# Queries staged through DRAM by halves in the layout of their reader, one read back, and two reordered producers in a fused attention and experts layer

### What is the reference?

```python
def attn(hidden_states, ...):
    q, k, v = proj(Wq, bq), proj(Wk, bk), proj(Wv, bv)
    attn = jnp.einsum('bhld,bhrd->bhlr', q, k) * scale
    dist = jnp.clip(arange(L)[None, :] - arange(L)[:, None], -LEFT, RIGHT) + LEFT
    rel = jnp.einsum('bhld,lrd->bhlr', q, dist_emb[dist]) * scale
    attn = softmax(attn + rel, axis=-1)
    out = jnp.einsum('bhlr,bhrd->bhld', attn, v)
    return out.transpose(0, 2, 1, 3).reshape(B, L, H) @ Wo.T + bo
def ffn(x):
    logits = x @ gate_w.T
    sel, rw = argmax(logits, -1), sigmoid(max(logits, -1))
    for e in range(8):
        xs = x * (rw * (sel == e))[:, None]
        out = out + (xs @ w_up[e].T) * silu(xs @ w_gate[e].T) @ w_down[e].T
    return out
x = x + attn(layernorm(x), ...)
x = x + ffn(layernorm(x))
```

### What does the change do?

The store of QP to `turned_q` becomes eight DMAs of 128 KB: four when the first half of QP is written, four when the second is; `turned_q` takes R's layout, 8 KB in a row for each partition, and R is loaded by one DMA. The second norm's rows are turned in bank BA instead of BC, and so wait for the first half of QD only. GpSimd cuts the query part of QK before the rest, and PE and ACT take the queries some chunks earlier. Half of the keys' selection (bank BC) moves ahead of `experts` on PE, and ACT copies that half first.

```diff
--- before.py
+++ after.py
@@ -320,12 +320,10 @@
                     if (due := last.count(NCH, NCH)) is not None:
                         sp.wait_ge(s_sc_full, due)
                         apart(sp, nxt)
-                    sp.wait_ge(s_qpd[nxt.par], nxt.half(16, 16))
+                    sp.wait_ge(s_qpd[nxt.par], nxt.half(128, 128))
                     apart(sp, nxt)
-                    for a in range(4):
-                        sp.dma_start(R[nxt.par][32 * a:32 * a + 32, :, :, :, :].rearrange(
-                            "p j g q a -> p j (g q a)"),
-                            turned_q[nxt.par, a].rearrange("(j p) x -> p j x", j=4)).then_inc(s_r[nxt.par], 16)
+                    sp.dma_start(R[nxt.par][:, :, :, :, :].rearrange("p j g q a -> p (j g q a)"),
+                                 turned_q[nxt.par]).then_inc(s_r[nxt.par], 16)
                 if cur.there():
                     sp.wait_ge(s_m16, cur.count(2, 2))
                     apart(sp, cur)
@@ -346,14 +344,18 @@
                                  Y[late.par][:, :, :]).then_inc(s_y[late.par], 16)
                 nxt2 = Batch(trip, u + 2)
                 if nxt2.there():
-                    if (due := nxt2.by(-2).half(64, 64)) is not None:
+                    if (due := nxt2.by(-2).half(16, 16)) is not None:
                         sp.wait_ge(s_r[nxt2.par], due)
                         apart(sp, nxt2)
-                    sp.wait_ge(s_qp, nxt2.count(2, 2))
-                    apart(sp, nxt2)
-                    sp.dma_start(turned_q[nxt2.par].rearrange("a p x -> p a x"),
-                                 QP[:, :, :].rearrange("p a x -> p (a x)")[:, 0:4 * NG * L].rearrange(
-                                     "p (a x) -> p a x", a=4)).then_inc(s_qpd[nxt2.par], 16)
+                    for half in range(2):
+                        sp.wait_ge(s_qp, nxt2.count(2, half + 1))
+                        apart(sp, nxt2)
+                        x = slice(2 * L * half, 2 * L * half + 2 * L)
+                        for a in range(4):
+                            sp.dma_start(turned_q[nxt2.par, 32 * a:32 * a + 32, :].rearrange(
+                                "p (j x) -> j p x", j=4)[:, :, x],
+                                QP[:, :, :].rearrange("p a x -> p (a x)")[:, NG * L * a:NG * L * a + NG * L][:, x]
+                                ).then_inc(s_qpd[nxt2.par], 16)
 
             run(sp, step_all)
             for par in range(2):
@@ -403,7 +405,7 @@
                     warm_up("max_chunk", bt)
                 if n == 0:
                     pe.wait_ge(s_z[bt.par], bt.half(64, 64))
-                    pe.wait_ge(s_r[bt.par], bt.half(64, 64))
+                    pe.wait_ge(s_r[bt.par], bt.half(16, 16))
                     pe.wait_ge(s_k4, bt.count(2, 2))
                     pe.wait_ge(s_kf, bt.count(1, 1))
                     if bt.fixed and bt.b == 0:
@@ -433,23 +435,26 @@
             def keys_far(bt):
                 if not bt.there():
                     return
-                pe.wait_ge(s_qk16, bt.count(2, 2))
+                pe.wait_ge(s_qk16, bt.count(4, 4))
                 if (due := bt.by(-3).count(1, 1)) is not None:
                     pe.wait_ge(s_eid, due)
                 if (due := bt.by(-1).count(1, 1)) is not None:
                     pe.wait_ge(s_kf, due)
                 select(BB, 1, slice(2 * L, NQK), range(NG), s_self_full)
 
-            def keys(bt):
-                if not bt.there():
-                    return
-                warm_up("keys", bt)
-                pe.wait_ge(s_qk16, bt.count(2, 2))
-                pe.wait_ge(s_qd, bt.count(2, 2))
-                if (due := bt.by(-1).count(2, 1)) is not None:
-                    pe.wait_ge(s_m16, due)
-                select(BA, 1, slice(L, 2 * L), (0, 1), s_selk_full)
-                select(BC, 1, slice(L, 2 * L), (2, 3), s_selk_full)
+            def keys(bt, half):
+
+                if not bt.there():
+                    return
+                if half == 1:
+                    warm_up("keys", bt)
+                    pe.wait_ge(s_qk16, bt.count(4, 4))
+                    pe.wait_ge(s_qd, bt.count(2, 2))
+                    select(BC, 1, slice(L, 2 * L), (2, 3), s_selk_full)
+                else:
+                    if (due := bt.by(-1).count(2, 1)) is not None:
+                        pe.wait_ge(s_m16, due)
+                    select(BA, 1, slice(L, 2 * L), (0, 1), s_selk_full)
 
             def pv(bt, half):
 
@@ -551,11 +556,9 @@
                     return
                 warm_up("x2_turn", bt)
                 pe.wait_ge(s_x2n, bt.count(2, 2))
-                if (due := bt.by(3).count(2, 2)) is not None:
+                if (due := bt.by(3).count(2, 1)) is not None:
                     pe.wait_ge(s_qd, due)
-                if (due := bt.by(2).count(1, 1)) is not None:
-                    pe.wait_ge(s_v, due)
-                turn(BC, lambda s, t: X2N[:, s, t, :], s_x2t_full)
+                turn(BA, lambda s, t: X2N[:, s, t, :], s_x2t_full)
 
             def queries(bt, half):
                 if not bt.there():
@@ -563,13 +566,12 @@
                 if half == 0:
                     warm_up("queries", bt)
                 if half == 0:
-                    pe.wait_ge(s_qk16, bt.count(2, 2))
+                    pe.wait_ge(s_qk16, bt.count(4, 2))
+                    pe.wait_ge(s_qk, bt.count(3, 3))
                     select(BA, 0, slice(0, L), (0, 1), s_selq_full)
                 else:
                     if (due := bt.by(-1).count(1, 1)) is not None:
                         pe.wait_ge(s_v, due)
-                    if (due := bt.by(-4).count(1, 1)) is not None:
-                        pe.wait_ge(s_x2t, due)
                     select(BC, 0, slice(0, L), (2, 3), s_selq_full)
 
             def logits(bt):
@@ -632,10 +634,11 @@
                 score_chunk(m1, 14)
                 max_chunk(i0, 15)
                 score_chunk(m1, 15)
+                keys(i1, 1)
                 experts(m2)
                 max_turn(i0)
                 pv(m1, 0)
-                keys(i1)
+                keys(i1, 0)
                 keys_far(i1)
                 pv(m1, 1)
                 values(i1)
@@ -663,11 +666,11 @@
                 score_chunk(i0, 7)
                 max_chunk(i1, 9)
                 score_chunk(i0, 8)
+                queries(i2, 0)
+                queries(i2, 1)
                 score_chunk(i0, 9)
                 max_chunk(i1, 10)
                 score_chunk(i0, 10)
-                queries(i2, 0)
-                queries(i2, 1)
                 max_chunk(i1, 11)
                 score_chunk(i0, 11)
                 score_chunk(i0, 12)
@@ -703,8 +706,8 @@
                     return
                 if (due := bt.by(-2).count(NCH, NCH)) is not None:
                     act.wait_ge(s_sc_full, due)
-                for half, bank in enumerate((BA, BC)):
-                    act.wait_ge(s_selk_full, bt.count(2, half + 1))
+                for half, bank in ((1, BC), (0, BA)):
+                    act.wait_ge(s_selk_full, bt.count(2, 2 - half))
                     copy(K4[bt.par][:, 2 * half:2 * half + 2, :],
                          bank[:, :].rearrange("p (g l) -> p g l", g=2), ACT.Identity,
                          bias=KB[:, 0:1]).then_inc(s_k4, 1)
@@ -726,7 +729,7 @@
                         act.wait_ge(s_zero, 1)
                     if (due := bt.by(-1).half(64, 64)) is not None:
                         act.wait_ge(s_z[1 - bt.par], due)
-                    if (due := bt.by(-1).half(16, 16)) is not None:
+                    if (due := bt.by(-1).half(128, 128)) is not None:
                         act.wait_ge(s_qpd[1 - bt.par], due)
                 act.wait_ge(s_selq_full, bt.count(2, half + 1))
                 copy(QP[:, :, 2 * L * half:2 * L * half + 2 * L].rearrange("p a (x z) -> p a x z", z=4)[:, :, :, 0],
@@ -766,7 +769,7 @@
                 if (due := bt.by(-1).count(2, 2)) is not None:
                     act.wait_ge(s_xm, due)
                 act.wait_ge(s_x2t_full, bt.count(1, 1))
-                copy(X2T[:, :, :], turned(BC), ACT.Copy).then_inc(s_x2t, 1)
+                copy(X2T[:, :, :], turned(BA), ACT.Copy).then_inc(s_x2t, 1)
 
             def turned_h(bt):
                 if not bt.there():
@@ -779,7 +782,7 @@
             def qk(bt):
                 if not bt.there():
                     return
-                if (due := bt.by(-1).count(2, 2)) is not None:
+                if (due := bt.by(-1).count(4, 4)) is not None:
                     act.wait_ge(s_qk16, due)
                 act.wait_ge(s_qk_full, bt.count(1, 1))
                 for kind in range(2):
@@ -1323,14 +1326,16 @@
             def qk(bt):
                 if not bt.there():
                     return
-                pool.wait_ge(s_qk, bt.count(3, 3))
+                pool.wait_ge(s_qk, bt.count(3, 1))
                 if (due := bt.by(-1).count(2, 2)) is not None:
```

(6 more changed lines are left out.)

### Where does the old version spend its time?

The page is one execution under the profiler, slowest core; times in us unless marked ns, Lnnn a source line. Parts: engine busy times, 40 slices in busy tenths (PEclk is TensorE's granted clock), DMA queues, the critical chain, the costliest instruction groups (busy, mean ns, idle before and its releaser), DMA issues.

```text
span 542.8 us, 19461 instructions
## 1 busy us (share of the span) xinstructions
PE 464.3 (86%) x8190; PEld 387.6 (71%) x8190; DVE 397.0 (73%) x1036; ACT 283.1 (52%) x530; POOL 149.9 (28%) x248
## 2 busy tenths in 40 slices
PE   5677987898897988888888989898988888888787
PEld 2345767788795978687787869696978787777545
DVE  6436547688777887878788878888887878795653
ACT  1324464657283755747483828384756657345210
POOL 3402202233242314142332424241314141213110
PEclk8778998899899899999999999999999999999999
DMA  6154352252506061423426260707061523300000
GB/s 173 58 127 131 68 147 51 101 97 94 115 31 177 2 178 31 144 64 106 103 92 118 74 134 12 197 2 196 14 181 28 158 42 123 75 17 8 11 11 11
DMA packets 38967, 47.51 MB, mean 88 GB/s; under 512 B 7392, under 2 KB 20064, under 8 KB 38880
## 3 DMA queue, kind: packets, MB, share of 16 engines
q1 hardware_dynamic: 35808, 42.07, 29.3%
q10 hardware_dynamic: 3072, 4.20, 3.2%
HBM read 23.05 MB, written 18.87 MB: 77 GB/s over the span
## 4 chain that ended last, share of the span: by engine, by line
PE 61%; DMA 12%; issue 9%; DVE 6%; ACT 4%; SPq 4%; POOL 2%; ACTq 1%; DVEq 0%; POOLq 0%
PE SC L388 9%; PE MX L388 9%; PE MX L395 6%; PE PO L467 6%; PE SC L395 6%; DMA Z<-M 6%; DMA turned_q<-QP 6%; PE MX L370 4%; PE BA L374 2%; PE BA L376 2%; PE BA L375 2%; SPq L326 2%; SPq L335 2%; PE BB L374 2%; PE BB L376 2%
## 5 line engine op out<-in xcount | busy, mean ns | idle before, releaser
L1037 DVE TRANSPOSE_TENSOR_REDUCE MXR<-MX 128x16 f32<-128x512 f32 x256 | 177.3, 708 | 73.1 <-PE MX L395 70.6
L697 ACT ACTIVATE PT<-SC 128x512 f32<-128x512 f32 x256 | 145.7, 597 | 80.6 <-PE SC L395 78.8
L388 PE MATMUL MX<-Z,K 128*128 128x128 f16 x832 | 81.7, 221 | 25.1 <-issue 22.7
L388 PE MATMUL SC<-Z,K 128*128 128x128 f16 x832 | 82.0, 222 | 7.8 <-DMA Z<-M 4.5
L388 PEld LDWEIGHTS MX<-Z,K 128*128 128x128 f16 x832 | 54.4, 99 | 30.7 <-issue 24.8
L395 PE MATMUL SC<-R,TZ 128*128 128x64 f16 x1408 | 71.5, 193 | 0.0
L395 PE MATMUL MX<-R,TZ 128*128 128x64 f16 x1408 | 71.2, 193 | 0.0
L467 PE MATMUL PO<-PT,VS 128*32 128x256 f32 x1024 | 61.9, 382 | 2.6 <-DVE OT L987 2.2
L395 PEld LDWEIGHTS SC<-R,TZ 128*128 128x128 f16 x1408 | 59.6, 98 | 0.0
L395 PEld LDWEIGHTS MX<-R,TZ 128*128 128x128 f16 x1408 | 59.3, 98 | 0.0
L388 PEld LDWEIGHTS SC<-Z,K 128*128 128x128 f16 x832 | 51.2, 98 | 10.7 <-DMA Z<-M 6.0
(11 more groups left out here) (133 smaller groups left out, 1016.8 us busy)
## 6 DMA issues: line engine op xcount, KB each, us to landing
turned_q<-QP SPq DMA_DIRECT2D x16, 1024.0 KB, 6.0
R<-turned_q SPq DMA_DIRECT2D x64, 256.0 KB, 4.7
Z<-QD ACTq DMA_DIRECT2D x64, 64.0 KB, 2.4
XF<-in_x SPq DMA_DIRECT2D x16, 128.0 KB, 4.1
XB<-in_x SPq DMA_DIRECT2D x16, 128.0 KB, 3.7
out<-Y SPq DMA_DIRECT2D x16, 128.0 KB, 1.9
Z<-M SPq DMA_DIRECT2D x64, 2.0 KB, 4.8
WF<-in_w_all SPq DMA_DIRECT2D x1, 768.0 KB, 4.4
```

The source lines that it names most:

```text
L388: last = mm(bank[:, P * g:P * g + P], keys_of, Z[bt.par][:, :, g, QR * lb:QR * lb + QR], start=g == 0, stop=g == NG - 1 and not groups, sk ...
L697: copy(PT[bt.par][:, rt, :, QR * lb:QR * lb + QR], SC[n % 2][:, :].rearrange("p (h l) -> p h l", h=NH), ACT.Exp, scale=SCALE).then_inc(s_e ...
L1037: v.tensor_reduce(MXR[:, rt, :].rearrange("p (j g b) -> p g j b", j=4, b=8)[:, :, :, lb], MX[n % 2][:, :].rearrange("p (h l) -> p h l", l= ...
```

### How fast was the old version?

| | |
|---|---|
| median of 3 runs (range) | 544.31 us (542.54 to 545.96) |
| the profiled execution: its own time, its span | 544.58 us, 542.8 us |
| mean granted TensorE clock | 0.969 |
| busy: PE / DVE / ACT / POOL | 464.3 / 397.0 / 283.1 / 149.9 us |
| shares of the chain that ended last: PE / DMA / issue / DVE | 61% / 12% / 9% / 6% |
| turned_q<-QP: issues, size, issue to landing | 16, 1024 KB, 6.0 us |
| R<-turned_q | 64, 256 KB, 4.7 us |
| out<-Y | 16, 128 KB, 1.9 us |
| Z<-M | 64, 2 KB, 4.8 us |

### What did the forecast say?

PE runs almost without pause in steady steps; its waits, two hanging on SyncE's queue, were to shrink. About 1.7 us a step over 14 steps gives 24 us, with 2 us from the first queries 26: 544.3 - 26 = 518 us (503 to 537).

### Faster or slower?

The kernel now needs 27.7% more time.

| | before | changed |
|---|---|---|
| median (range) of 5 runs | 542.54 us (536.86 to 545.96) | 691.32 us (689.76 to 694.86) |
| ratio to before, 95% interval | | 1.277 (1.272 to 1.282) |
| span of the profiled execution | 542.8 us | 693.1 us |
| mean granted TensorE clock | 0.969 | 0.881 |
| turned_q<-QP, first issue to R's first issue, one steady step | 6.0 us | 16.1 us |

What follows compares the result with a forecast made beforehand.

Steps and rivals of the forecast that it cites:

- how long the eight stores take: SyncE's store of QP: eight issues at 0.45 us take 3.6 us, 1.9 us to land, last down about 5.7 us after first issue.
- The way to the other side: Store of QP: 1 KB rows and eight issues make it 3 us longer, 554 us; slower by over 1%: chance 0.08.
- The rival's price: Steady steps: a store 3 us longer lands R later after Y and lengthens each of 14 steps by 0.7 us.
- the 1.0 us a step that TensorE had waited to turn the second norm's rows: PE's path from Y to the first max_chunk: loses the turn's wait for QD's second half, about 1.06 us.
- the 0.4 us it had waited for the experts' numbers: PE, experts' numbers: most of the 0.43 us wait in each of 14 steps goes, half the keys filling it.
- The first sequence's queries: Start of the kernel: these queries start about 2 us sooner, added to the steps' 24 us to make 26 us.
- R as one DMA: SyncE's queue: R costs one issue, so Z<-M goes out 1.35 us sooner; 8 KB rows shorten R's transfer a little.
- The compute part of the forecast: PE's path from Y to first max_chunk shortens about as much as R's; a step gains about 1.7 us, 14 steps 24 us.

### Why was the prediction wrong?

The forecast was 518 us (503 to 537), with 0.85 for faster; the time is 691.3 us, 27.7% slower.

**Main cause: the new stores run on few of the 16 DMA engines, by the rule below on 4.** Writing turned_q in R's layout made the outermost dimension of each store's destination 4 long (j), where it had been the 128 partitions. While the stores ran alone, the mean busy share of the engines was 0.2 and the rate 95 GB/s; the one store of before ran at 0.9 and about 360 GB/s. R's load went out 16.1 us after the store's first issue instead of 6.0 us, and TensorE, which needs R for the first max_chunk of a sequence, stood still 9.4 us in the step instead of 1.8 us, and 124.5 us instead of 22.7 us at this place in the whole span. Two kernels whose stores differ in this dimension alone (eight half stores of 1 KB runs, R by four loads; an unused row after every 32 makes the 4) took 582.3 us with 128 and 723.6 us with 4: 141 us. Runs of 2 KB don't help: four stores of 2 KB runs on an outermost dimension of 4 took the kernel before to 723.7 us. The Trainium skill, "DMA: Bandwidth & Descriptors", the section on the semaphore's increment by 16, says that a DMA is spread over the largest number of engines up to 16 that divides the outermost dimensions of both its sides; here these are 128 and 4, which gives 4. The trace agrees: the busy share and the rate are about a quarter of those before.

**The step that failed: how long the eight stores take.** The prediction put 0.45 us for an issue, the price of one of R's loads, and 1.9 us to land, the time of the 128 KB write of `out`, and had the last store down 5.7 us after the first issue. Both prices came from DMAs whose outermost dimension is a multiple of 16. The sum counted bytes and issues and not the shape of the destination. In fact the issues took 7.55 us and the landing 8.5 us more, 16.1 us in all. By its own terms the sum is 3.6 + 1.9 = 5.5 us and not 5.7, a slip without weight. With 128 rows outermost the same eight stores needed 6.7 us, so the sum was about 1 us short even for a well-shaped store.

**The way to the other side was named, but with the wrong mechanism and size.** It held that 1 KB rows and eight issues would make the store 3 us longer and give 554 us. Eight 1 KB stores of 128 rows in place of the one store did cost: 582.3 us against 550.8 us with the store as before, with R going out 6.7 us after the first issue instead of about 5. These 31 us are a fifth of the loss. The rival's price was wrong too: it gave 3 us of a longer store 0.7 us a step, while here R's load went out 1.7 us later and each step took 2.4 us more (32.3 against 29.9 us), as TensorE waited longer and at a lower granted clock (0.946 against 0.972). The number of DMA engines was named nowhere.

**A cost that wasn't in the sum: the clock.** In the 9 us without work the granted clock fell to 0.50, the 1.2 GHz level, and TensorE kept that level for the first 5.3 us of work, about 2.6 us in that step. PE's busy time grew by 29 us over the span, about a fifth of the loss.

**A second miss: the earlier queries.** The prediction had no term for them. It took as gained the 1.0 us a step that TensorE had waited to turn the second norm's rows, and most of the 0.4 us it had waited for the experts' numbers. Both waits did go. But taking the queries earlier puts ScalarE's four copies of them (together 4 us) ahead of the exponentials of chunk 10, behind which they had stood before, and score_chunk 12 needs these exponentials done to have a free bank. TensorE then waits 1.5 us a step there (23.6 us in the span, 3.0 before). With only the store undone the kernel took 550.8 us, 2.0% more than before; with the queries' places put back too, 529.0 us, 1.6% less than before, and the wait was 3.0 us again. The first sequence's queries, which were to start 2 us sooner, were copied 1.0 us sooner (20.2 instead of 21.2 us into the span).

**What held.** R as one DMA costs one issue of 0.34 us instead of four of together 1.8 us, and the stores of the row maxima (Z<-M) go out 0.45 us after R's first issue instead of 1.9 us. The first max_chunk starts 5.4 us after R's first issue; with four loads it was 8.1 us before, and 7.1 us behind the same slow stores. Two kernels whose eight stores both have the 4 outermost differ by 32 us: 723.6 us with R by four loads, 691.3 us (the changed kernel) with R by one. They also differ in the stride of the writes and weren't run on one chip, so this is an indication of the single load's worth. The compute part of the forecast was right in kind only: without the store and the early queries the change gives 9.7 us, where 24 us had been summed for the steps. The largest part that didn't come is the turn's 1.0 us a step, which returned as a wait for ScalarE's copy of the turned rows (11.5 of 13.8 us).

**What stays open.** A store in R's layout with a multiple of 16 outermost wasn't tried. The source has 32j + p as its partition, so it would be cut by j as well, into 16 stores of 32 rows (32 with halves). What halves and one load would bring together with well-shaped stores isn't measured. Nor is it shown why the one store landed 1.2 us sooner in the two kernels that had it back (4.8 and 4.7 us against 6.0).

### What carries over to other kernels?

Read a DMA's access patterns for their outermost dimension before its bytes: a rearrange that put a 4 in front cost about three quarters of the rate here, with runs of 1 KB and of 2 KB. Its sign in a narrow window was a flat busy share of 0.2 to 0.3 at a quarter of the usual rate. Price a new DMA only by rows of one with the same shape. And before moving an engine's copies forward, look at what then queues behind them: here copies placed ahead of one exponential held up PE through the two score banks.

### What did the runs show of the hardware?

- A DMA's issue became dearer with the 4 outermost: the 128 KB stores took a median of 0.60 us (0.51 at least) to issue with an outermost dimension of 4, and 0.45 us (0.32 at least) with 128; single ones took up to 2.8 us with 4, and up to 1.4 us with 128.
- The other queue suffered as well. ScalarE's four issues of Z<-QD took 4.52 us in the changed kernel's step and 2.44 us before, and landed a median 5.2 instead of 2.4 us later. With the eight stores kept and 128 outermost, the four took 2.45 us to issue and landed a median 2.5 us later. The copies of the keys stand behind them on ScalarE, so `values` on PE waited 1.1 us in the step shown (19.1 us in the span; 1.8 us with 128 outermost).
- The tail of the slow store fell from 95 to 47 to 24 GB/s, which reads as four, two and one engine of about 24 GB/s each, with runs of 1 KB. Sixteen of them at 360 GB/s are 22.5 GB/s each.
